# GNN stack, load stage: layer-norm tiles spread over more steps, one save of partial sums moved, start-up loads reordered

**Profiler page.** How to read it: one execution, slowest core, us unless ns; L and a number is a source line. 1 busy time by engine, 2 the same in 40 slices (tenths; PEclk the granted TensorE clock), 3 DMA queues, 4 the chain that set the end, 5 groups by cost and what they waited for, 6 DMA issues and landing times.

```text
span 2141.8 us, 26712 instructions
## 1 busy us (share of the span) xinstructions
PE 2058.9 (96%) x10489; PEld 1494.3 (70%) x10560; DVE 1413.2 (66%) x2228; ACT 1441.2 (67%) x1754; POOL 2.1 (0%) x12
## 2 busy tenths in 40 slices
PE   5789999999989999999999999999999999999998
PEld 4678885555545555545545478888888888888887
DVE  5787684000042324424347899999999999999664
ACT  5765677464556555565664668888888878787973
POOL 0000000000000000000000000000000000000000
PEclk9999999999999999999999999999999999999999
DMA  8898435010221121421128564354453435352200
GB/s 300 283 382 297 142 119 197 20 40 20 73 85 50 40 79 40 128 86 40 60 64 308 159 215 169 143 179 160 157 182 138 177 143 196 105 218 79 100 20 10
DMA packets 102686, 289.35 MB, mean 135 GB/s; under 512 B 45216, under 2 KB 52128, under 8 KB 86048
## 3 DMA queue, kind: packets, MB, share of 16 engines
q1 hardware_dynamic: 96320, 276.10, 37.8%
q10 hardware_dynamic: 6240, 11.54, 1.6%
HBM read 245.63 MB, written 33.58 MB: 130 GB/s over the span
## 4 chain that ended last, share of the span: by engine, by line
PE 87%; DVE 7%; ACT 2%; issue 2%; DMA 1%; POOL 0%; SPq 0%; DVEq 0%; ACTq 0%; POOLq 0%
PE ps L1739 40%; PE ps L1650 31%; PE ps L1667 6%; PE ps L1535 5%; PE ps L1709 2%; ACT work L607 1%; PE ps L1619 1%; DMA feat<-in_adj 1%; DVE stat L1290 1%; ACT big L607 1%; PE ps L1593 0%; DVE work L1289 0%; DVE acc L1092 0%; DVE stat L1129 0%; DMA work<-in_x 0%
## 5 line engine op out<-in xcount | busy, mean ns | idle before, releaser
L607 ACT ACTIVATE work<-big 128x1024 bf16<-128x1024 uint8 x440 | 461.4, 1053 | 314.5 <-PE ps L1650 305.0
L1650 PE MATMUL ps<-work,feat 128*128 128x512 bf16 x3001 | 662.1, 380 | 8.2 <-DVE feat L1216 4.3
L1650 PEld LDWEIGHTS ps<-work,feat 128*128 128x128 f16 x3072 | 300.7, 98 | 366.3 <-issue 7.0
L1739 PE MATMUL ps<-big,work 128*128 128x257 f32 x2048 | 450.9, 381 | 4.9 <-ACT work L940 4.9
L1739 PE MATMUL ps<-big 128*128 128x257 f32 x2048 | 449.4, 380 | 4.1 <-ACT big L940 4.1
L1739 PEld LDWEIGHTS ps<-big,work 128*128 128x128 f32 x2048 | 388.4, 190 | 60.8 <-issue 4.8
L1739 PEld LDWEIGHTS ps<-big 128*128 128x128 f32 x2048 | 388.3, 190 | 60.1 <-ACT big L940 4.9
L1535 PE MATMUL ps<-feat,work 128*128 128x256 f16 x2048 | 229.3, 274 | 18.0 <-DVE work L1154 8.6
L1535 PEld LDWEIGHTS ps<-feat,work 128*128 128x128 bf16 x2048 | 198.8, 98 | 47.5 <-DVE work L1154 11.4
L932 ACT ACTIVATE big<-feat,uv_sb 128x512 f32<-128x512 f32 x256 | 163.3, 710 | 21.2 <-PE ps L1739 21.1
L932 ACT ACTIVATE work<-feat,uv_sb 128x512 f32<-128x512 f32 x256 | 163.4, 713 | 16.3 <-PE ps L1739 15.2
(11 more groups left out here) (160 smaller groups left out, 1362.9 us busy)
## 6 DMA issues: line engine op xcount, KB each, us to landing
big<-in_adj_t SPq DMA_DIRECT2D x64, 1024.0 KB, 4.9
feat<-in_adj SPq DMA_DIRECT2D x56, 1024.0 KB, 6.9
work<-in_adj_t SPq DMA_DIRECT2D x86, 512.0 KB, 6.4
feat<-in_adj_t SPq DMA_DIRECT2D x42, 512.0 KB, 6.4
h_spill<-work SPq DMA_DIRECT2D x32, 512.0 KB, 3.6
feat<-h_spill SPq DMA_DIRECT2D x32, 512.0 KB, 4.7
x_spill<-work SPq DMA_DIRECT2D x24, 512.0 KB, 2.6
work<-x_spill SPq DMA_DIRECT2D x16, 512.0 KB, 3.8
```

The costliest lines, as they stand in the source:

```text
L607: return nc.scalar.activation(out_, in_, ACT.Copy, **kw)
L1650: ins = mm(ps[:, bank + f, :], parts[:, j, h, f * P:(f + 1) * P], stage[:, g % STAGES, jj, :], start=(fresh and h == 0), stop=(end and h = ...
L1739: ins = mm(ps[:, 4 * s + t, 0:YW], quads[k % RING][:, jj, t * P:(t + 1) * P], Yb[:, j, s, :], start=(j == 0), stop=(j == NT - 1), skip_gro ...
```

**Timings so far.**

- time, median of 3: 2141.85 us (2138.8 to 2143.56)
- profiled execution: 2143.56 us, span 2141.8 us
- TensorE matmul busy, whole span: 2058.9 us, 96%
- VectorE, ScalarE busy: 66%, 67%
- degree sums of chunks 0, 3, 4, 7 on TensorE (ends of those chunks): 47.9, 129.7, 154.1, 235.4 us
- one tile: transpose, weight product on TensorE: 0.71, 0.88 us, where the clock is full
- one tile: statistics on VectorE: 0.43 + 0.18 us
- one tile: ReLU, transpose copied, y0 copied on ScalarE: 0.50, 0.38, 0.38 us
- cast of a piece on ScalarE, VectorE; count on VectorE: 1.05, 0.68, 0.42 us
- two scans of the weights on VectorE: 1.21 us each
- save of partial sums on ScalarE: 1.01 us

**Computes.**

```python
h = jnp.maximum(_layernorm(x, axis=-1), 0.0)
# _L0_gnn_ref(h, adj, weightr, weightd, bias)
A = adj + jnp.eye(N, dtype=adj.dtype)
deg = A.sum(axis=1)
dinv = jnp.where(deg > 0, jax.lax.rsqrt(deg), 0.0)
A = A * dinv[:, None] * dinv[None, :]
R = x[:SIZE_U] @ weightr
D = x[SIZE_U:] @ weightd
h = jnp.concatenate([R, D], axis=0)
out = A @ h + bias
x = x + jax.nn.leaky_relu(out, negative_slope=0.01)
...
# then _L1_gnn_ref (two adj products), _L2_gnn_ref (one), _L3_gnn_ref (attention masked by adj)
```

**Change tried.**

- The steps of the tiles are spread: the first tile of chunk 0 comes at step 4 and that of chunk 7 at step 49 of 128, in place of 0 and 35. Statistics come one tile a step, beginning five steps ahead.
- VectorE copies `y0` for chunks 0 to 3 only, ScalarE for chunks 4 to 7 (before: 0 to 5, and 6 and 7).
- From tile 24 on, transposes and `y0` use a single PSUM bank each, and so each waits for the copy of the tile just before it.
- The weights are loaded before the first six pieces, the second chunk of x behind them.
- In chunk 7 ScalarE saves the partial sums at step 7 of the chunk in place of step 0.
- After the load, the four leaky ReLUs of a chunk follow each other with no staging between.

```diff
-    H0_AT = [0, 5, 10, 15, 20, 25, 30, 35]
-    Y0_DVE = 6
+    H0_AT = [4, 10, 17, 23, 30, 36, 43, 49]
+    Y0_DVE = 4
...
-            return ps[:, 4 + 2 * k, k * 2 * P:(k + 1) * 2 * P].rearrange("p (k n) -> p k n", k=FB)
+            return ps[:, 4 if k == 0 and n < 6 * TPC else 6, k * 2 * P:(k + 1) * 2 * P].rearrange("p (k n) -> p k n", k=FB)
...
-            return ps[:, 5 + 2 * (n % 2), 0:F]
+            return ps[:, 5 if n % 2 == 0 and n < 6 * TPC else 7, 0:F]
...
             load_x(x_in, 0, 0)
-            for g in range(2):
+            sp.dma_start(w_sb[:, 0:KB[0], :], w_gcn.rearrange("(k p) f -> p k f", p=P)).then_inc(weights_in, 16)
+            for g in range(NQ):
                 load_piece(0, g)
-            sp.dma_start(w_sb[:, 0:KB[0], :], w_gcn.rearrange("(k p) f -> p k f", p=P)).then_inc(weights_in, 16)
             load_x(x_in, 1, 1)
-            for g in range(2, NQ):
-                load_piece(0, g)
...
-                    if c > 3 and g == 0:
+                    if c > 3 and g == (7 if c == 7 else 0):
                         save_sums(c - 2)
...
-            def leaky(c, tiles):
-
-                for t in tiles:
+            def leaky(c):
+
+                for t in range(TPC):
...
                         done = stage_next(m)
-                        leaky(c, (0, 1))
-                        done = stage_next(m + 1)
-                        leaky(c, (2,))
-                        done = stage_next(m + 2)
-                        leaky(c, (3,))
+                        leaky(c)
                         done = stage_next(m + 3)
...
-                            if n == max(first - 3 + t // 2, 0):
+                            if n == max(first - 5 + t, 0):
                                 x_stats(e, t)
-                        if n == max(first - 1, 0):
+                        if n == first - 1:
                             means(e)
...
-                wait(pe, h0_t_evac, n - 1)
+                wait(pe, h0_t_evac, n - 1 if n < 6 * TPC else n)
...
-                wait(pe, y0_out, n - 1)
+                wait(pe, y0_out, n - 1 if n < 6 * TPC else n)
```

**Outcome.** Change in run time: +0.99%.

The changed kernel takes 2162.69 us (median; 2160.46 to 2164.28) against 2141.66 us for the kernel before, a ratio of 1.0099 (95% interval 1.0081 to 1.0116): 21 us slower. The profiled executions differ by 19.0 us in span, 2160.8 against 2141.8.

A forecast was written before the change was run, and what follows sets the result against it. The prediction took waits between ScalarE, VectorE and TensorE as the bound early in the load, and TensorE after it. Load -6.5, save +7.3, leaky ReLUs -0.5 sum to +0.3 us: 2142 us, range 2133 to 2150.

The forecast's parts named there:

- The late save: Chunk 7: the first early pair waits for ScalarE's save, starting about 217.8 in place of 209.94; +7.3 us stays.
- The early gain: Start of the load: lighter steps end chunk 0 some 8 us earlier, and chunk 1 gives about 1 us.
- Chunks 2 and 3: Load stage: they take over about 8 tiles of 0.71 + 0.88 us on TensorE and lose some 2.5 us.
- The leaky ReLUs: After the load: bundling them is hidden by pairs staged ahead; perhaps -0.5 us.
- a ring of four staged pairs: After the load: four staged pairs of 1.76 us each hide the bundled leaky ReLUs from TensorE.
- The rival that I named on the slow side: Load: tile steps of chunks 2 and 3 give back the whole early gain, 2149 us; chance of slower 0.26.
- The rival on the fast side: Load: chunks 2 and 3 run at DMA's pace, 12 us gained before chunk 7, 2136 us; chance of faster 0.28.

**Why the prediction was wrong.**

I forecast no change (2142 us): a net gain of about 6.5 us in the load stage, a loss of 7.3 us from the late save of partial sums, and perhaps 0.5 us gained from the bundled leaky ReLUs. The kernel took 2162.69 us against 2141.66, 21.0 us more. No single part made it: all three were losses. With only the save moved the kernel took 2150.26 us against 2140.47 (+9.8), with only the load stage changed 2147.84 (+7.4), with only the leaky ReLUs bundled 2144.85 (+4.4). The largest part of the time lost, and so the main cause, is the save: TensorE stands 9.5 us at the head of chunk 7 and then runs at half clock for a while. The largest miss of the forecast is another step, the load stage: -6.5 us forecast, +7.4 measured.

1. **The late save: mechanism right, size short.** I had the first early pair waiting for ScalarE to come past the last y0 split, and took +7.3 us. The idle time came as forecast, about 7.3 us more than before. What I left out is the clock: in the gap the granted clock fell to 0.55, it was 0.50 in the 5 us from 220 us on, and the 14 pairs took 26.95 us in place of 24.8. With only the save moved, chunk 7 grew by 9.4 us, 7.3 of them idle and 2.1 by the clock, and the timed medians say 9.8. The Trainium skill, "TensorE: Matmul & The Clock Gate", section "What's actually happening", has the array at 1.2 GHz when idle or cold and at 2.4 GHz when busy; the rows agree, with 0.50 behind the gap and 1.00 from 230 to 235 us. That this delay would stay to the end, since TensorE is the bound from there, was right: with only the save moved, the stretch from the end of chunk 7 to the second layer took 102.9 us, against 102.8 before.

2. **The early gain: right in sign, over-sized.** I said that lighter steps would end chunk 0 about 8 us earlier and chunk 1 a further 1 us. The start went as forecast: VectorE cast piece 7 at 23.50 us (forecast about 24, before 28.66). What followed gave less. Comparing the kernel with only the load changed with one whose load stage was untouched, chunk 0 ended at 42.9 against 45.2 us and chunk 1 took 29.5 against 31.6 us: 4.4 us together. Over all profiles with the new load (three) and the old one (five for chunk 0, four for chunk 1), the means differ by 3.1 and 2.4 us. The profile of the kernel before that I worked from had itself a late chunk 0 (47.9 us; the same code gave 44.1 to 45.9 elsewhere). How much of the gain is the order of the first loads and how much the tiles' steps was not measured.

3. **Chunks 2 and 3: the step of the load's sum that failed.** I had them take over eight tiles and lose 2.5 us. Eight tiles of 0.71 + 0.88 us are 12.7 us of TensorE's time, so this counted on slack there for most of it. They lost 12.9: 35.5 against 26.6 us and 26.2 against 22.2 us. Chunk 3 already kept TensorE busy 19.57 of 22.24 us with its ten early pairs, so four tiles (6.4 us) could only lengthen it. With single banks and the tiles of the last two chunks put late, in the kernel before, chunk 3 took 26.5 us (23.2 with the banks alone), and the whole kernel 3.0 us more. Neither who copies y0 (VectorE for two more chunks: 2149.02 against 2147.84 us) nor the single PSUM banks (2142.03 against 2140.41 us, at most 3 us by the interval) explains the 7.4 us. In chunk 2 TensorE's idle time hardly grew (5.4 against 4.9 us) and its busy time grew by 8.5 us: by an estimate from the rows, 4.9 us for more tile matmuls and 3.3 us because the mean clock was 0.88 in place of 1.00, with 0.25 us in the early pairs. So I took for slack what was mostly TensorE's own time, and left out the clock here too. Why the clock was lower there was not tested.

4. **The leaky ReLUs: step wrong.** I had a ring of four staged pairs, 7 us of work, hide ScalarE's pause. That counts the ring as full. In the middle chunks after the load, ScalarE and VectorE together already took 13.87 us for a chunk in the kernel before (first leaky ReLU of one chunk at 300.52 us, of the next at 314.39), longer than TensorE's 12.40 us, so the ring was draining and ran empty at 308.7 us. Bundled, the cycle is 14.27 us, as ScalarE no longer stages in VectorE's pauses, and the ring is empty at 274.8 us. TensorE waited 7.9 us in place of 3.0, and the kernel took 4.4 us more. The Trainium skill, "PSUM — Partial Sum Buffer", section "Engine vs sequencer instructions", calls ScalarE's queue strict FIFO; the trace agrees, with no staged pair between 284.3 and 289.3 us while ScalarE waited three times for VectorE.

The rival that I named on the slow side, chunks 2 and 3 giving back the whole early gain, did happen and went further (4.4 gained, 12.9 lost); I gave it 2149 us by keeping the leaky ReLUs at no cost and the clock out. The rival on the fast side, these chunks running at the pace of DMA, did not: DMA was busy 0.86 and 0.80 in them. Its terms add up to 2136.7 us, not to the 2136 that I wrote.

**What to carry to other kernels.**

Work moved from a stretch where TensorE has slack to one where it has little can cost more than it gives (here 12.9 against 4.4 us): ask for each chunk what the bound engine has left before spreading steps evenly by their number. Before calling a ring deep enough, compare the producer's whole cycle with the consumer's: if the producer's is the longer, the ring drains, and once it is empty every pause of the producer shows. A wait put at the head of a stretch that TensorE bounds costs its length and then the slow clock behind it (here 7.3 and some 2 us).

**What the runs showed of the hardware.**

- An idle gap of 9.5 us took the granted clock to 0.50, and the 14 pairs behind it took 26.9 us, some 2.1 us more than the 24.8 before; the gaps of 1.4 to 1.9 us between blocks of seven pairs did not lower it (12.40 us for each block, against 7 x 1.76 = 12.3).
- The clock also fell without so long a gap. With single banks and the last two chunks' tiles put late, TensorE stood 2.27 us and, after a degree sum of 0.25 us, 1.54 us at the end of chunk 1. The granted clock was then 0.70 from 75 to 80 us and 0.50 from 80 to 90, and the six early pairs of chunk 2 took 16.06 us in place of 11.05.
- The end of chunk 0 moved between 44.1 and 47.9 us in five profiles whose code is alike up to there, while three timed medians of the kernel before lay at 2140.4, 2140.5 and 2141.7 us; a milestone in the first 50 us of one profile is good to a few us only.
